# Cross-attention and routed FFN: the relayout transfers split by part, and the engine orders rearranged

### What does this kernel compute?

```python
# x, ctx: (16, 256, 256) f32; 16 heads of depth 16; 8 experts
def attention(xn, ctx, mask):
    q, k, v = heads(xn @ Wq + bq), heads(ctx @ Wk + bk), heads(ctx @ Wv + bv)
    logits = einsum("bhqd,bhkd->bhqk", q, k) / 4 + mask * -1e9
    return merge(softmax(logits) @ v) @ Wo + bo

def routed_ffn(xt):                      # T = 4096 tokens, capacity C = T / 8
    probs = softmax(xt @ wg); idx = argmax(probs)
    loc = position of the token among the earlier tokens of its expert
    keep = loc < C
    return keep * max(probs) * (W[idx] @ xt + b[idx])

x = x + attention(layernorm(x), ctx, mask)
out = x + routed_ffn(layernorm(x))
```

### What was edited?

Each relayout is issued in three items, one for each part: three transfers for the high part, two for the middle, one for the low. Each waits for its own part alone; other transfers stand between the items. The items of SyncE, GpSimd, ScalarE, VectorE and TensorE are put in a new order, and with TensorE's order the shared PSUM banks are assigned anew. The arithmetic and the number and sizes of transfers and instructions stay as they were.

```diff
-        BANK = {"R": 2, "V": 0, "C2T": 1, "MTb": 0, "X2T": 2, "NT": 1, "K": 0,
-                "XT": 2, "L": 0, "O": 1, "MTa": 2, "C1T": 0, "Q": 1}
+        BANK = {"R": 2, "V": 0, "MTb": 1, "C2T": 2, "X2T": 1, "NT": 2, "K": 0,
+                "XT": 1, "L": 0, "MTa": 2, "O": 1, "C1T": 0, "Q": 1}
...
-                def relayout(task, st):
+                def relayout(task, part, st):
...
-                        wait(sp, split_done[task], i + st + 1)
+                        wait(sp, (high_done, mid_done, split_done)[part][task], i + st + 1)
...
                         for n, pair in enumerate(PAIRS):
-                            sp.dma_start((qs, ks)[side][n:TERM:len(PAIRS), s],
-                                         parts[:, side, pair[side]]).then_inc(stack_landed[side][s], 16)
+                            if pair[side] == part:
+                                sp.dma_start((qs, ks)[side][n:TERM:len(PAIRS), s],
+                                             parts[:, side, part]).then_inc(stack_landed[side][s], 16)
...
-                relayout("Q", 0)
-                load_c(3)
+                relayout("K", 0, 0)
+                negmax_rows(1, -2)
+                load_residual(-1)
+                mask_row(0)
+                load_c(2)
+                load_x(3)
+                relayout("Q", 0, 0)
+                relayout("K", 2, 0)
+                relayout("K", 1, 0)
+                relayout("Q", 1, 0)
                 negmax_rows(0, -1)
-                load_residual(0)
-                load_x(3)
-                negmax_rows(1, -1)
-                relayout("K", 1)
+                relayout("Q", 2, 0)
                 store(-3)
-                mask_row(1)
...
                 # GpSimd
                 low_part("K", 2)
-                residual(-1)
                 rest_part("Q", 2)
+                negmax_parts(0, 1)
+                residual(0)
                 low_part("Q", 2)
-                negmax_parts(0, 1)
+                xnT_low(3)
                 token_and_seen(-3)
-                xnT_low(3)
                 rest_part("K", 3)
-                scatter(-3)
                 rstd2(-1)
                 negmax_parts(1, 1)
+                scatter(-3)
...
                 # ScalarE: negmax_evac(1, 0) goes from behind probabilities(4) to before
                 # probabilities(3), negmax_evac(0, 1) from behind probabilities(11) to behind
                 # probabilities(10); mid_part("K") from the head of a turn to the end of the one before
...
                 # TensorE
-                router(-3)
                 by_key(0)
+                router(-3)
...
                 values(0)
+                negmax(1, 0)
...
-                negmax(1, 0)
...
                 by_key(10)
+                negmax(0, 1)
...
                 output(-1)
-                negmax(0, 1)
...
-                queries(3)
                 by_query(15)
+                queries(3)
```

More of the change, by code:

```diff
@@ L225, in xattn_moe @@
         ROUTE = ROUTE1 + ROUTE2
-        STAGE = {"R": -3, "V": 0, "C2T": -1, "MTb": 0, "X2T": -2, "NT": -1, "K": 3,
-                 "XT": 3, "L": -3, "O": -1, "MTa": 1, "C1T": 0, "Q": 3}
+        STAGE = {"R": -3, "V": 0, "MTb": 0, "C2T": -1, "X2T": -2, "NT": -1, "K": 3,
+                 "XT": 3, "L": -3, "MTa": 1, "O": -1, "C1T": 0, "Q": 3}
         FIRST, LAST = -3, B - 1 + 3
@@ L681, in expert_exp @@
                         a.activation(le[:, :, :], ld[:, :, :], ACT.Exp).then_inc(le_ready, 1)
-                mid_part("K", 2)
                 probabilities(0)
@@ L689, in turn @@
                 high_part("Q", 2)
+                negmax_evac(1, 0)
+                probabilities(3)
                 values(0)
-                probabilities(3)
+                expert_exp(-3)
                 probabilities(4)
-                negmax_evac(1, 0)
                 probabilities(5)
@@ L696, in turn @@
                 probabilities(6)
+                probabilities(7)
                 anT_high(-1)
-                probabilities(7)
                 mid_part("Q", 2)
-                expert_exp(-3)
                 projected("K", 3)
@@ L704, in turn @@
                 xnT_evac(3)
+                probabilities(10)
+                negmax_evac(0, 1)
+                probabilities(11)
                 sums_evac(0, 0)
-                probabilities(10)
-                probabilities(11)
                 xnT_high(3)
-                negmax_evac(0, 1)
                 probabilities(12)
@@ L714, in turn @@
                 probabilities(15)
+                mid_part("K", 3)
                 if known == -2:
@@ L895, in turn @@
                 maximum(5)
+                normalise1(3)
                 one_hot(-3)
-                normalise1(3)
                 maximum(6)
@@ L910, in turn @@
                 maximum(14)
+                maximum(15)
                 softmax_rows(0, 0)
-                maximum(15)
                 if known == -2:
@@ L1137, in locations @@
                         r.then_inc(made["L"], 1)
+                by_key(0)
                 router(-3)
-                by_key(0)
                 by_query(0)
@@ L1170, in turn @@
                 by_query(9)
-                locations(-3)
                 times_v(2, 0)
                 times_v(3, 0)
+                locations(-3)
                 by_key(10)
+                negmax(0, 1)
                 by_query(10)
@@ L1183, in turn @@
                 by_query(13)
-                sums_T(0, 0)
                 times_v(4, 0)
@@ L1187, in turn @@
                 by_key(14)
+                sums_T(0, 0)
                 by_query(14)
                 by_key(15)
+                by_query(15)
                 queries(3)
-                by_query(15)
             looped(pe, turn)
```

### Where does the old version spend its time?

One profiled execution on the slowest core, in us unless ns is written; L12 is line 12 of the kernel. 1 busy time (PEld: TensorE's weight loads), 2 busy tenths in 40 slices (PEclk: granted clock), 3 DMA queues, 4 the chain that ended last, 5 costly groups with the idle time before them and its releaser, 6 DMA issues.

```text
span 478.0 us, 12247 instructions
## 1 busy us (share of the span) xinstructions
PE 396.3 (83%) x3588; PEld 308.3 (64%) x3588; DVE 353.0 (74%) x937; ACT 278.4 (58%) x565; POOL 286.1 (60%) x488
## 2 busy tenths in 40 slices
PE   0564888999999998999999999999888995269940
PEld 0451665778767776777778778777665764258830
DVE  6224565988987897989899998989684845359860
ACT  2341467877867785868787787877664672012200
POOL 4565383765666676667768676776651434407773
PEclk9875799999998998999999999999897999569995
DMA  6169765426361635354363725427271231085321
GB/s 197 50 177 333 159 233 149 119 86 181 91 199 51 204 85 165 92 158 133 113 163 109 218 74 173 119 83 191 56 202 48 91 97 58 20 268 157 103 95 62
DMA packets 59786, 64.10 MB, mean 134 GB/s; under 512 B 6531, under 2 KB 56677, under 8 KB 59618
## 3 DMA queue, kind: packets, MB, share of 16 engines
q1 hardware_dynamic: 54690, 51.01, 38.6%
q0 software_dynamic: 4224, 12.08, 6.9%
q10 hardware_dynamic: 832, 0.53, 0.4%
HBM read 21.59 MB, written 16.93 MB: 81 GB/s over the span
## 4 chain that ended last, share of the span: by engine, by line
PE 50%; SPq 12%; issue 10%; DVE 9%; DMA 8%; POOL 7%; ACT 1%; POOLq 1%; DVEq 0%; ACTq 0%
PE bank L996 13%; SPq L348 10%; PE bank L1043 10%; PE bank L1027 9%; PE bank L1013 9%; PE bank L987 5%; DMA qs<-nm_rows 4%; DVE g_y L957 2%; DVE mx L770 2%; PE bank L1121 2%; DMA out<-ks,g_tok 2%; POOL parts L484 1%; DVE ks L963 1%; POOL out L577 1%; PE bank L1215 1%
## 5 line engine op out<-in xcount | busy, mean ns | idle before, releaser
L770 DVE TENSOR_REDUCE mx<-bank 128x2 f32<-128x512 f32 x256 | 166.3, 685 | 49.3 <-PE bank L1027 47.2
L600 ACT ACTIVATE probs<-bank 128x512 f32<-128x512 f32 x256 | 145.5, 596 | 62.1 <-PE bank L1013 60.9
L1013 PE MATMUL bank<-qs,ks 102*128 102x256 bf16 x512 | 99.9, 278 | 12.7 <-DMA qs<-nm_rows 11.6
L1027 PE MATMUL bank<-ks,qs 99*128 99x256 bf16 x512 | 102.2, 283 | 8.2 <-issue 5.9
L1043 PE MATMUL bank<-probs,v_sb 128*32 128x256 f32 x1024 | 72.0, 401 | 0.0
L1013 PEld LDWEIGHTS bank<-qs,ks 102*128 102x128 bf16 x512 | 43.8, 100 | 40.6 <-issue 18.2
L1027 PEld LDWEIGHTS bank<-ks,qs 99*128 99x128 bf16 x512 | 43.4, 99 | 33.0 <-issue 13.9
L477 POOL TENSOR_TENSOR qk<-qk,parts 128x512 f32<-128x512 f32 x32 | 37.3, 1166 | 19.0 <-ACT parts L646 19.0
L484 POOL TENSOR_TENSOR parts<-qk,parts 128x512 bf16<-128x512 f32 x32 | 37.2, 1162 | 17.8 <-ACT parts L652 17.7
L577 POOL DMA_INDIRECT out<-ks,g_tok x32 | 32.2, 1008 | 22.3 <-DVE ks L963 13.4
L996 PE MATMUL bank<-cT,g_rows 128*128 128x256 f32 x192 | 30.6, 316 | 15.8 <-POOL cT L462 15.8
(11 more groups left out here) (109 smaller groups left out, 727.8 us busy)
## 6 DMA issues: line engine op xcount, KB each, us to landing
ks<-parts SPq DMA_DIRECT2D x96, 128.0 KB, 2.4
qs<-parts SPq DMA_DIRECT2D x96, 128.0 KB, 2.7
slots_d<-weT POOLq DMA_DIRECT2D x8, 520.0 KB, 6.9
g_rows<-slots_d SPq DMA_DIRECT2D x8, 520.0 KB, 5.3
x_sb<-in_x SPq DMA_DIRECT2D x16, 256.0 KB, 3.5
c_sb<-in_ctx SPq DMA_DIRECT2D x16, 256.0 KB, 3.3
xr<-in_x SPq DMA_DIRECT2D x16, 256.0 KB, 3.1
out<-rows SPq DMA_DIRECT2D x16, 256.0 KB, 2.3
```

Of the source, the lines that this page charges most:

```text
L600: a.activation(probs[:, n % PROBS], P2[n % 2][:, :], ACT.Exp, scale=SCALE).then_inc(exp_done, 1)
L770: v.tensor_reduce(mx[:, h // HH, :, h % HH], P1[h % 2][:, :].rearrange("p (q t) -> p q t", q=TC), AX.X, ALU.max, negate=True).then_inc(max ...
L1013: r = t_.matmul(P2[n % 2][:, j * S:(j + 1) * S], ks[0:KROWS, slot, h, c * P:(c + 1) * P], qs[0:KROWS, slot, h, :], start=True, stop=True)
L1027: r = t_.matmul(P1[h % 2][:, q * S:(q + 1) * S], qs[0:XROW, s, h, q * P:(q + 1) * P], ks[0:XROW, s, h, :], start=True, stop=True)
```

### How long did it take before?

| | |
|---|---|
| median of three executions | 475.18 us |
| profiled execution | 479.86 us, its span 478.0 us |
| PE (TensorE matmul) busy | 396.3 us (83%) |
| DVE (VectorE) busy | 353.0 us (74%) |
| ACT (ScalarE) busy | 278.4 us (58%) |
| POOL (GpSimd) busy | 286.1 us (60%) |
| chain that ended last | PE 50%, SyncE's queue 12%, issue 10%, DVE 9%, DMA 8%, POOL 7% |

### Did it help?

The edit saved 3.8% of the run time.

The kernel after takes 457.27 us (four executions, 456.83 to 457.73), against 475.18 us: a ratio of 0.9615, 95% interval 0.9587 to 0.9643. The profiled execution took 457.73 us, its span 456.0 us.

What follows compares the result with a forecast made beforehand. The prediction took TensorE as the bound in the best stretch, and elsewhere at times the row maxima's transfer, held by SyncE's list. Sum: 475.2 - 7 (waits) - 2 (clock) = 466 us, plus 1 us for new waits: 467 us, range 459 to 475.

Steps and rivals of the forecast that it cites:

- The prediction's other reason: In SyncE's list: the key side's maxima cannot begin before the last of the three parts; no size of its own.
- the start stays: Projections of the first batches: claimed to stay as they were, with no term in the sum.
- 7 of the 11.6 us, with 2 us of clock: TensorE's waits for the row maxima's transfer: 7 of 11.6 us go, with 1 to 3 us of low clock behind them.
- the prediction's own row from 140 to 160 us: Stretch before the change with one such wait: granted clock 0.91, 173 matmuls where 202 would fit, about 2.9 us lost.
- the earlier transposes and evacuations of the maxima: First half's maxima: their transposes and evacuations move earlier, as part of removing the waits; no size of its own.
- 1 us for new small waits: Kernel as a whole: 1 us kept back for new small waits, taking 466 us to 467 us.
- The rival forecast: SyncE held at a late part: by_query(0) or a bank claim waits about 0.5 us in 16 turns; 479 us, slower 0.10.
- The 4 us that its sum takes off again: In the slower case's sum, 475.2 + 8 - 4 = 479 us: the 4 us subtracted, set against the old waits' cost.

### Why was the prediction right in its direction and missed the size?

**The main cause.** The kernel gains 17.9 us (ratio 0.9615) because of SyncE's new list. SyncE issues in order, at 0.6 us a relayout transfer. In the kernel before, the first half's row maxima lay finished behind those transfers for 1.1 to 4.9 us in 14 of 16 batches, and TensorE waited 11.6 us for their transfer. In the kernel after, high and middle parts leave early, the maxima leave ahead of the last query part, 0.6 us or less after they are finished in 15 of 16 batches, and TensorE's waits for them are gone. With only SyncE's list and the split changed, the kernel took 455.53 us where the kernel before took 478.14 on the same chip, a ratio of 0.954: all of the gain. About a third of it is another effect of the same list, an earlier start of the first batch: a kernel with that alone had a ratio of 0.984.

**What was read rightly.** The prediction said that the maxima stood behind twelve relayout transfers and that TensorE waited for it. It did, and the new places need the split. Starting from the kernel before with the load of the expert biases moved up (469.97 us, ratio 0.984), the split at the old places left 6.9 us of waits and took 467.64 us (on another chip, ratio 0.987), so it gained nothing that can be told by itself; the new places without the split traded the waits for the maxima for 36.4 us of waits for the query relayout and took 519.28 us (1.096); both together took 455.53 us (0.954). The prediction's other reason, that the key side's transfers cannot begin before the last part is made, carries little: with that lifted and the places kept, the maxima still lay finished for 1.1 to 4.0 us in 15 of 16 batches.

**The step that failed: "the start stays".** The prediction took the start as untouched by SyncE's list and put it at nothing. The first `by_query` (the logits for the row maxima of batch 0) began at 37.15 us instead of 42.04, and by 120 us of the span the kernel after was 102 matmuls ahead, 10.1 of the 22.0 us of span. Not all of that is the start, for 3.1 us of the waits for the maxima lay there too. The load of the expert biases alone, moved to the front of the kernel before, brought the first `by_query` to 36.93 us, 52 of the 102 matmuls, or 5.1 us, and a ratio of 0.984 (0.9746 to 0.9935), about a third of the effect of the whole list. Two things were overlooked. SyncE's list also fixes when the first batch's stacks land: the "issue" wait of 5.94 us in front of the first `by_query` was the wait for a transfer that the profile did not name. And the list, turned by a turn, lets the 1 MB load of the expert biases go at 14.2 us instead of 30.1 us. In its old place it stood between the two relayouts of batch 0, and the query transfers took 5.9 us to land; beside the late load in the new list they took 5.9 us again, and 2.4 us without it. With the new list the load's place no longer matters much: with the load put back late the kernel took 458.67 us, and its ratio of 0.961 is that of the full change. So the effects do not add up; what the load cost was a delay that the blocks of six could not hide.

**The second step: 7 of the 11.6 us, with 2 us of clock.** This term was too small. The prediction left 4.6 us of waits standing, and all of the 11.6 us went. They were worth more than their length as well. From 120 to 220 us, away from the start, 3.4 us of waits went and 5.8 us were gained; the prediction's own row from 140 to 160 us had 2.9 us lost around a single wait of 1.2 us, while its sum put only 2 us of clock beside 7 us of waits. As an estimate from these runs, the sum wanted some 5 us for the start and the other 12 to 13 of the 17.9 us for the waits.

**The clock.** That a wait costs more than its length was borne out. In the kernel with the new places and no split, sixteen value products behind a wait took 1.87 us instead of 1.00, at a granted clock of 0.57 from 251 to 255 us: most of it at 1.2 GHz, the lower of TensorE's two levels, instead of 2.4. The Trainium skill, "TensorE: Matmul & The Clock Gate", Part 1, says that the clock gate follows how busy the array has been; by that rule, the trace agrees.

**What was not seen: the engine orders.** The prediction counted the earlier transposes and evacuations of the maxima as a help. No run shows any. With the new orders of the four engines and SyncE as before, the kernel took 503.49 us, 5.8% more than before: in the turn read, GpSimd makes the low query part behind the maxima's parts, for which it idles 2.28 us, the block of six waits for the low part, and over the kernel TensorE's waits for the maxima rise to 20.8 us. The prediction kept 1 us for new small waits; the waits for VectorE's maxima grew by 3.2 us, to 5.1 us, and only with the new orders, for with SyncE's list alone they are 1.7 us. From 220 to 320 us the kernel after has 1004 matmuls, the kernel with the list alone 1012. The kernel without the new orders (455.53 us, 0.954) cannot be told from the full change.

**The other side.** The rival forecast, 479 us by waits of `by_query(0)` for a late part, did not come about with the split. It is what the unsplit blocks at the new places did, at far more than its price: 36.4 us of waits, where it had 8 us. The 4 us that its sum takes off again had no reason given.

What stays open: how much of the 6.7 us after 320 us comes from each item. Of the waits for the maxima 5.1 us lay there, but no run took that stretch apart. The profiled execution of the kernel before was 4.7 us above its median, so the stretches add up to 22.0 us and not to 17.9.

### What carries over to other kernels?

On an engine that issues transfers in order, an item that waits for several stages of data holds everything behind it until the last stage, and for the issuing of all its transfers even when they are ready: cut it by stage, and put the urgent transfer between the cuts. Try the two together, for here neither paid alone and the new place without the cut cost over a tenth. And when a list is turned by an iteration, look at what that does to the one-time items that hang on it, such as a large load in the prologue; a first wait that the profile calls "issue" may be a transfer's landing.

### What did the runs show of the hardware?

The record of the granted clock can say full speed where the matmuls ran at half. In the kernel after it is given as 1.00 from 20 to 40 us, and yet a projection of twelve matmuls took 2.93 us there; at the same 1.00 later a projection of the same shape took 1.67.

```profile
31.21 2.93 PE L1001 MATMUL bank<-xnT,g_rows 128*128 128x256 f32 x12 [2.79 <-POOL xnT L474]
...
60.07 1.67 PE L1001 MATMUL bank<-cT,g_rows 128*128 128x256 f32 x12
```

In the kernel before the clock of the same 20 to 40 us is given as 0.68, and its projection took 2.93 us too; another at 47.05 us, where the clock is given as 0.50, took 2.91 us. So this group ran at the same lower clock in both kernels, and for it the difference in the record is none in the work.

The granted clock of the first stretch is to be checked against the duration of a known group. The Trainium skill, "TensorE: Matmul & The Clock Gate", warns that the clock-gate events of a trace have been seen to be unreliable on this chip; this trace agrees.

From 220 to 320 us the DMA engines were busy for half the time on average (a share of 0.49 before and 0.52 after), and the relayout transfers landed no faster after the change (a median of 3.0 and 3.3 us over the kernel, against 2.4 and 2.7). What held the maxima back was SyncE's order and its 0.6 us a transfer. The Trainium skill, "DMA: Bandwidth & Descriptors", Rules for kernel authors, says that spreading transfers over issuing engines only saves issue time. Issue time ahead of the maxima is what this change took away; no run here tried another issuing engine.
